# Second layer of a two-layer language tower: causal masking by select, split parts on ScalarE, joint layer norms, new order

## The diff under test

- The transposed logits get no mask matmul. After the exponential, a select on GpSimd writes zero over the excluded half of the diagonal blocks, and the weighted values wait for it.
- The second parts of queries and keys are no longer a VectorE subtraction: ScalarE casts the float32 remainder.
- The statistics of the "four" and "tern" layer norms are taken together, each kind with its own statistics, mean and root tiles; small copies that stood between dependent instructions give way to maxima of other units.
- The output bias is added on GpSimd.
- VectorE, ScalarE, GpSimd and TensorE get a new order of their pieces.

Left out below: names of semaphores, the three tiles per kind, the mask's halved shape. `scale` reads the tiles of its kind.

```diff
+                    def causal(b, u):
+
+                        if has(b):
+                            pool.wait_ge(exp_done, b * PR + u + 1)
+                            diagonal = pT[:, u % DEEP, :, 0:2 * P].rearrange("p j (c q) -> p j c q", c=NT)
+                            pool.affine_select(diagonal, diagonal, pattern=[[0, 2], [0, NT], [1, P]],
+                                               compare_op=ALU.is_ge, fill=0.0, base=0,
+                                               channel_multiplier=-1).then_inc(causal_done, 1)
+
+                    def root(kind, c):
+
+                        if has(c):
+                            q, n = turn[kind, c], KINDS.index(kind)
+                            pool.wait_ge(ln_stat, q * NT + NT)
+                            pool.tensor_tensor(rstd3[:, n], mv3[:, n, :, 1], half[:, 2:4], ALU.add).then_inc(pow_step, 1)
+                            pool.wait_ge(pow_step, q + 1)
+                            pool.tensor_tensor(rstd3[:, n], rstd3[:, n], half[:, 0:2], ALU.pow).then_inc(ln_rstd_done, 1)
+
+                    def output_bias(c):
+
+                        if has(c):
+                            pool.wait_ge(h_done, c + 1)
+                            if has(c - 1):
+                                pool.wait_ge(stored, c * 16)
+                            pool.tensor_tensor(res[:], h[:, c * NT:(c + 1) * NT, :],
+                                               bf[:].unsqueeze(1).to_broadcast([P, NT, D]), ALU.add).then_inc(bias_done, 1)
+
+                    for b in STEPS:
+                        causal(b, 0)
+                        value_bias(b)
+                        causal(b, 1)
+                        causal(b, 2)
+                        root("four", b - 1)
+                        root("tern", b + 3)
+                        causal(b, 3)
+                        output_bias(b - 1)
+                        for u in range(4, 8):
+                            causal(b, u)
+                        root("attn", b + 3)
...
+                    def second_part(c, a):
+
+                        if has(c):
+                            act.wait_ge(rest_done, 2 * c + a + 1)
+                            act.activation(parts[:, a, 1], rest[:, a], ACT.Copy).then_inc(second_done, 1)
+
                     for b in STEPS:
                         c = b + 2
                         exponentials(b, 0)
                         copy_xT(b - 1, 3)
-                        copy_yT("attn", c)
                         exponentials(b, 1)
                         copy_nrow(b, 1)
+                        copy_yT("attn", c)
...
                             act.wait_ge(k_ps, c + 1)
                             copy_qk(act, 1, q32, parts, k_done, (1,), (0, 1))
+                        second_part(c, 0)
                         exponentials(b, 3)
                         if has(c):
                             act.wait_ge(v_ps, c + 1)
                             if has(c - 1):
                                 act.wait_ge(va_done, c * NT)
                             act.activation(vst[:].rearrange("p t d -> p (t d)"), bank(2), ACT.Copy).then_inc(v_done, 1)
+                        second_part(c, 1)
                         copy_yT("four", b - 1)
...
+                    def carried(c, u):
+
+                        if has(c):
+                            maxima(c, u)
+                        else:
+                            n = (1, 2, 6, 7).index(u)
+                            dve.tensor_copy(passed[:, n:n + 1], half[:, n:n + 1])
...
                         if has(c):
-                            dve.tensor_copy(passed[:], half[:])
-                            ln_statistics(dve, c, turn[kind, c], ln_step, ln_stat)
+                            for i in range(NT):
+                                dve.bn_stats(stats3[:, KINDS.index(kind), i, :], h[:, c * NT + i, :]).then_inc(ln_step, 1)
+
+                    def aggregate(kind, c):
+
+                        if has(c):
+                            n = KINDS.index(kind)
+                            for i in range(NT):
+                                dve.bn_aggr(mv3[:, n, i, :], stats3[:, n, i, :]).then_inc(ln_stat, 1)
...
                         if has(c):
...
-                    def split(c, a, copied, done):
+                            q, n = turn[kind, c], KINDS.index(kind)
+                            if q > 0:
+                                dve.wait_ge(yT_ps, q)
+                            dve.wait_ge(ln_rstd_done, q + 1)
+                            for i in range(NT):
+                                dve.tensor_scalar(y[:, i, :], h[:, c * NT + i, :], mv3[:, n, i, 0:1], rstd3[:, n, i:i + 1],
+                                                  ALU.subtract, ALU.mult).then_inc(y_done, 1)
+
+                    def remainder(c, a, copied):
 
                         if has(c):
                             dve.wait_ge(copied, c * 2 + 2)
-                            dve.tensor_tensor(parts[:, a, 1], q32[:, a], parts[:, a, 0], ALU.subtract).then_inc(split_step, 1)
-                            dve.tensor_tensor(rest[:, a], q32[:, a], parts[:, a, 0], ALU.subtract).then_inc(split_step, 1)
-                            dve.wait_ge(split_step, c * 4 + 2 * a + 2)
+                            if has(c - 1):
+                                dve.wait_ge((q_parts, k_parts)[a], c)
+                            dve.tensor_tensor(rest[:, a], q32[:, a], parts[:, a, 0], ALU.subtract).then_inc(rest_done, 1)
+
+                    def third_part(c, a, done):
+
+                        if has(c):
+                            dve.wait_ge(second_done, 2 * c + a + 1)
                             dve.tensor_tensor(parts[:, a, 2], rest[:, a], parts[:, a, 1], ALU.subtract).then_inc(done, 1)
...
                     for b in STEPS:
+                        c = b + 2
+                        both = [r for r in (("four", b - 1), ("tern", b + 3)) if has(r[1])]
                         maxima(b + 1, 0)
                         if has(b - 1):
                             attention_out(dve, b - 1, 1, xo_ps, out_step, h_done)
-                        maxima(b + 1, 1)
-                        if has(b - 1):
                             dve.wait_ge(h_done, b)
-                            statistics("four", b - 1)
-                        maxima(b + 1, 2)
+                        carried(b + 1, 1)
+                        for r in both:
+                            statistics(*r)
+                        if both:
+                            dve.wait_ge(ln_step, (turn[both[-1]] + 1) * NT)
+                        carried(b + 1, 2)
+                        for r in both:
+                            aggregate(*r)
+                        remainder(c, 0, q_done)
+                        maxima(b + 1, 3)
                         scale("four", b - 1)
-                        statistics("tern", b + 3)
-                        maxima(b + 1, 3)
-                        split(b + 2, 0, q_done, q_parts)
+                        third_part(c, 0, q_parts)
+                        remainder(c, 1, k_done)
+                        maxima(b + 1, 4)
+                        maxima_parts(b + 1, 0)
                         scale("tern", b + 3)
+                        third_part(c, 1, k_parts)
                         if b == STEPS[0]:
                             clear_tiles()
-                        maxima(b + 1, 4)
-                        split(b + 2, 1, k_done, k_parts)
-                        maxima_parts(b + 1, 0)
-                        if has(b - 1):
-
-                            if has(b - 2):
-                                dve.wait_ge(stored, (b - 1) * 16)
-                            dve.tensor_tensor(res[:], h[:, (b - 1) * NT:b * NT, :],
-                                              bf[:].unsqueeze(1).to_broadcast([P, NT, D]), ALU.add).then_inc(bias_done, 1)
                         maxima(b + 1, 5)
                         if has(b - 1):
                             dve.wait_ge(bias_done, b)
@@ -1507,11 +1581,14 @@
                             dve.tensor_tensor(h[:, rows, :], h[:, rows, :], bank(2).rearrange("p (t d) -> p t d", t=NT),
                                               ALU.add).then_inc(ffn_done, 1)
                             dve.wait_ge(ffn_done, b + 4)
-                            statistics("attn", b + 3)
-                        maxima(b + 1, 6)
+                        carried(b + 1, 6)
+                        statistics("attn", b + 3)
+                        if has(b + 3):
+                            dve.wait_ge(ln_step, (turn["attn", b + 3] + 1) * NT)
+                        carried(b + 1, 7)
+                        aggregate("attn", b + 3)
+                        maxima_parts(b + 1, 1)
                         scale("attn", b + 3)
-                        maxima(b + 1, 7)
-                        maxima_parts(b + 1, 1)
 
...
                         rows = slice(0, FULL if transposed else STACK)
                         for j in range(2):
```

(45 more changed lines are left out.)

## The program it belongs to

```python
def layernorm(x, eps=1e-05):
    return (x - mean(x)) / sqrt(var(x) + eps)

def L1_attn(x):                       # 16 heads of 16
    q, k, v = x @ Wq + bq, x @ Wk + bk, x @ Wv + bv
    mask = triu(full((s, s), -inf), k=1)
    scores = (einsum('bqhd,bkhd->bhqk', q, k) + mask) * (1 / sqrt(hd))
    return einsum('bhqk,bkhd->bqhd', softmax(scores), v)

def L1_ffn(x):
    return real(ifft(fft(x) @ w)) + bias

h = tok(x)
h = h + L0_attn(layernorm(h))
h = h + L0_ffn(layernorm(h))          # "tern" in the kernel
h = h + L1_attn(layernorm(h))         # "attn"
h = h + L1_ffn(layernorm(h))          # "four"
```

## Baseline

| what | value |
|---|---|
| median of 3 runs (range) | 1873.28 us (1867.57 to 1878.34) |
| the profiled execution: its time, span | 1865.05 us, 1863.2 us |
| PE, DVE, ACT, POOL busy over the span | 88%, 68%, 58%, 28% |
| 1520 to 1550 us: PE, DVE, ACT, POOL busy | 27.21, 23.60, 14.91, 4.08 of 30 us |
| granted TensorE clock, 1520 to 1550 us | 1.00 |

### One profiled run, no edit

The page is one execution under the profiler, slowest core; times in us unless marked ns, Lnnn a source line. Parts: engine busy times, 40 slices in busy tenths (PEclk is TensorE's granted clock), DMA queues, the critical chain, the costliest instruction groups (busy, mean ns, idle before and its releaser), DMA issues. The chain is left out here.

```text
span 1863.2 us, 41541 instructions
## 1 busy us (share of the span) xinstructions
PE 1635.4 (88%) x15606; PEld 1456.5 (78%) x15606; DVE 1264.6 (68%) x3683; ACT 1087.1 (58%) x2727; POOL 517.0 (28%) x1048
## 2 busy tenths in 40 slices
PE   6856754999999999999999999999947988988986
PEld 6745543899999999998999999999936777777764
DVE  4557774666776677677667767766645777777864
ACT  2467764566767766675766667566713444444543
POOL 1547871122223222222222222222210111111100
PEclk9978875999999999999999999999977999999998
DMA  5667783333033213302320331220023343343440
GB/s 153 161 183 219 214 260 119 86 92 92 4 92 93 51 44 92 93 20 75 92 69 27 92 93 37 59 75 3 1 68 103 109 149 107 117 149 115 123 137 18
DMA packets 100543, 180.96 MB, mean 97 GB/s; under 512 B 16109, under 2 KB 78829, under 8 KB 92493
## 3 DMA queue, kind: packets, MB, share of 16 engines
q1 hardware_dynamic: 99910, 176.73, 34.0%
q10 hardware_dynamic: 432, 1.57, 0.2%
HBM read 111.01 MB, written 78.25 MB: 102 GB/s over the span
## 5 line engine op out<-in xcount | busy, mean ns | idle before, releaser
L961 POOL TENSOR_TENSOR ya<-ey,e 128x32 f32<-128x32 f32 x768 | 283.6, 380 | 754.3 <-ACT e L998 749.4
L1218 PE MATMUL ps<-ey 128*128 128x144 f32 x3072 | 414.8, 288 | 3.0 <-DVE ey L1092 2.7
L1218 PEld LDWEIGHTS ps<-ey 128*128 128x128 f32 x3072 | 387.4, 190 | 13.5 <-DVE ey L1092 12.9
L998 ACT ACTIVATE e<-ps 128x288 f32<-128x288 f32 x768 | 296.4, 419 | 145.3 <-PE ps L1218 112.0
L1242 PE MATMUL ps<-gu,e 128*128 128x144 f32 x2560 | 346.5, 289 | 0.4 <-DVE gu L1080 0.4
L1242 PEld LDWEIGHTS ps<-gu,e 128*128 128x128 f32 x2560 | 322.6, 190 | 10.0 <-issue 9.3
L1011 ACT ACTIVATE ey<-ps 128x288 f32<-128x288 f32 x640 | 248.3, 410 | 99.4 <-PE ps L1242 69.3
L1080 DVE SCALAR_TENSOR_TENSOR gu<-ey,e 128x256 f32<-128x256 f32 x640 | 270.0, 422 | 0.0
L1092 DVE SCALAR_TENSOR_TENSOR ey<-ey,ya 128x32 f32<-128x32 f32 x640 | 115.0, 189 | 190.0 <-ACT ey L1011 172.1
L1077 DVE SCALAR_TENSOR_TENSOR gu<-e,ey 128x32 f32<-128x32 f32 x768 | 158.5, 211 | 81.2 <-ACT e L998 77.0
L1529 PE MATMUL ps<-mask,identb 128*128 128x256 bf16 x512 | 144.2, 282 | 42.7 <-DVE nmax L1434 15.3
(11 more groups left out here) (182 smaller groups left out, 3030.9 us busy)
## 6 DMA issues: line engine op xcount, KB each, us to landing
k_scratch<-expo SPq DMA_DIRECT2D x16, 1024.0 KB, 5.5
k2n<-k_scratch SPq DMA_DIRECT2D x16, 1024.0 KB, 11.7
qstk<-tok_parts SPq DMA_DIRECT2D x16, 768.0 KB, 5.5
kstk<-tok_parts SPq DMA_DIRECT2D x16, 768.0 KB, 8.2
tok_parts<-partsb SPq DMA_DIRECT2D x32, 384.0 KB, 2.6
tok_parts<-partsb SPq DMA_DIRECT2D x32, 256.0 KB, 2.9
tok_parts<-tok_parts SPq DMA_DIRECT2D x28, 256.0 KB, 7.0
tok_parts<-partsa SPq DMA_DIRECT2D x18, 384.0 KB, 2.6
```

The source lines that it names most:

```text
L961: pool.tensor_tensor(ya[:, a], ey[:, a, :, P:EW], e2[:, a, :, P:EW], ALU.add).then_inc(ya_done, 1)
L998: act.activation(e2[:, a], prod(a)[:, :, 0:EW], ACT.Copy).then_inc(sq_act, 1)
L1218: last = pe.matmul(prod(a)[:, i, 0:EW], ey[:, a, i, 0:P], ey[:, a, i, :], start=True, stop=True)
```

## A guess before measuring

The prediction took TensorE and the loop through the DMA queue to bind together. About -0.3 us a block, -4.5 us over 15 blocks, and perhaps 1.5 us more in the last blocks gave 1867 us, range 1846 to 1886.

## On the chip

The edit cost 0.56% of the run time.

The changed kernel takes 1880.96 us (median of 9 runs, 1876.02 to 1887.53), the kernel before beside it 1869.37 us (9 runs, 1864.99 to 1878.34): ratio 1.0056, 95% interval 1.0033 to 1.0078 (the ratios in this text are those recorded with the runs, not quotients of the medians). It is slower, clear of the noise. The profiled execution took 1879.74 us, with a span of 1878.0 us.

The account below looks back on a forecast made before the run.

Parts of the forecast that it names:

- the sum of gains: Whole kernel: -0.6 to 0.05 us per block, middle -0.3, over 15 blocks -4.5 us; last blocks perhaps 1.5 us more.
- the 28 us of mask matmuls: TensorE: 16 mask matmuls of 0.11 us leave each block, 1.76 us a block, 28 us over 16 blocks.
- the loop through the DMA queue binds: Second layer: key projection, key parts, stores and load, next key projection take 27.46 us; about 0.9 us of removed masks inside.
- TensorE issuing nearly without pause: Second layer, blocks of about 27 us: TensorE presses at once with the loop; a mask matmul holds it 0.11 us.
- a block gains 0.3 us net: Each block: net change from -0.6 to 0.05 us, in the middle -0.3, over 15 blocks -4.5 us.
- The forecast wait of 0.3 to 0.95 us for the select: Weighted values: TensorE waits 0.3 to 0.95 us for GpSimd's select, delaying the next maximum and key parts as much.
- the last blocks give 1.5 us more: End of the kernel: last blocks, paced by exponential and transposed logits, may give 1.5 us more.
- only free VectorE: Output bias and joint layer norm: they free only VectorE, which the loop does not wait for; no size given.
- The strongest rival: Select takes some 2 us, weighted values 1.6 us later, loop 0.75 us longer a block, 1885 us; slower by over 0.5%: 0.22.

## Afterwards

### Why the prediction was wrong

The forecast was 1867 us, 0.3% below the 1873.28 us known then; by the medians of 9 runs each the changed kernel is 11.6 us slower than the one before. The step that failed is the sum of gains, 0.3 us in each block and 1.5 us in the last ones. In the profiled executions ten blocks took 283.4 us instead of 275.5 us, and the end 61.3 us instead of 52.0 us.

The main cause: the 28 us of mask matmuls were taken from an engine that did not set the time of a block. A loop did: key projection, key parts, stores, loads, logits, 27.2 to 27.5 us in both kernels. TensorE's freed time became waiting for loads (4.0 us before, 23.8 us after, over some eleven blocks), and behind the longest waits its clock fell; and the new order made the end 9 us longer. With useless matmuls in the waits of the changed kernel the ratio to the kernel before went from 1.0056 to 1.0011, with the old order in the last three steps to 1.0013, with both to 0.9992 (0.9977 to 1.0007).

- That the loop through the DMA queue binds was right, and more than the forecast said. Moving one subtraction of the keys ahead of a maximum made the changed kernel 22.7 us faster (1858.29 us). Moving the key subtractions in the kernel before made that 15.9 us faster (1855.42 us), with every mask in place. The forecast had TensorE issuing nearly without pause, as a bound just as near; it was about 1 us a block away, as the kernel before with its keys moved took 26.33 us a block.
- That a block gains 0.3 us net, 4.5 us in all, failed. In undisturbed blocks it held nearly: 8.66 instead of 8.93 us from load to key projection, 8.72 instead of 8.28 us to the key parts, 9.82 instead of 10.25 us to the next load, 27.2 us in sum. The forecast wait of 0.3 to 0.95 us for the select held too: 0.64 us in a block, with a select of 0.64 us alone, but 1.34 us for the fourth one, which runs beside VectorE's subtractions and is the one that the weighted values wait for. Missed was what an idle TensorE does: in three of ten blocks the clock fell behind waits of 2.9 to 3.3 us, and these took 30.3 to 30.8 us. Of that 1.8 us each were a row store that landed after 4.0 to 4.2 us instead of 2.3 us. Such late stores came in the kernel before (3.86 us) and in the one with filled waits too; why stays open.
- That the last blocks give 1.5 us more failed worst: the end grew from 52.0 to 61.3 us. The forecast looked at the exponentials there, and not at the scaling of the Fourier layer's `y`. In the 14th block two more maxima stand ahead of it on the chain (1.4 us), and in each of the last three blocks it runs beside GpSimd's bias, in two of them beside a select as well (3.1 us). The other 4.8 us lie in stretches with selects on the chain and with TensorE at its lower clock.
- That the joint layer norm and the bias on GpSimd "only free VectorE" failed with it. In the end the scaling takes 1.60 us instead of 0.75 us beside the bias, and up to 1.91 us where a select runs just ahead of it. With the bias alone put back on VectorE the end was 59.1 us long and the time 1881.14 us, no measurable gain; with the old order as well the end was 56.8 us and the time 1874.12 us. So both have a part, and their shares are not settled.
- The strongest rival, a select of 2 us that holds back the weighted values, was not what happened: the select is short, and with the keys moved the kernel with all its selects took 1858.29 us. What the select is worth was not isolated. With masks instead of it the changed kernel took 1903.25 us, but there the bias came to run beside the scaling in every block, and TensorE waited 0.85 us for it each time. With the select alone, in the old order, the kernel took 1887.77 us; there VectorE waited 15.2 us for roots of the layer norms, which stand behind selects, before 3.4 us.

The clock is first what the windows show: 1.00 while TensorE was fed, 0.74 and 0.69 in the two stretches behind a wait of 2.86 us, 1.00 all along where the waits were filled. A wait of 2.96 us left it at 1.00. The Trainium skill, "TensorE: Matmul & The Clock Gate", section "What's actually happening", says that "the default state is throttled, and activity releases the throttle"; the runs here agree, with a clock that went from 0.93 to 1.00 between 1550 and 1600 us by useless work alone.

### What to carry to other kernels

Before taking work off the busiest engine, follow the chain around one period of the pipeline. If it passes through stores and loads, the work that comes just ahead of the store is the one to move, and work taken off elsewhere came back here as waiting, in places with the lower clock behind it. Taking a piece out of one engine's queue, or putting one in, moves all that stands behind it: look at what each then runs beside. An order that is hidden in the middle of a pipeline must be judged at its end too, where each piece lies bare.

### What the runs showed of the hardware

- A select over 128 x 512 float32 values on GpSimd took 0.64 us, and 1.34 us while VectorE ran subtractions of two SBUF tensors. VectorE's scaling of two 128 x 256 tiles took 0.72 to 0.75 us alone, 1.57 to 1.60 us beside GpSimd's bias, and 1.81 and 1.91 us beside a select and then the bias. The Trainium skill, "GPSIMD Engine Reference", section "Specifications", tells that GpSimd shares its SBUF interfaces with VectorE, with contention against VectorE instructions in a two-port mode or with two SBUF inputs; the first pair here agrees, and there GpSimd lost. In which mode the scaling ran no run here shows; there VectorE lost.
- Matmuls whose result is overwritten can pay: 16 in each block held the granted clock at 1.00 across waits for loads, at no measurable cost to the block (27.3 us in most of them).
- The landing of one 8 KB store on the chain varied from block to block, between 2.26 and 3.86 us in the kernel before and between 2.24 and 4.17 us in the changed one, with no cause that was found.
